# Attention softmax: halvings of both tiles of a pair in one GpSimd operation, and 12 instead of 10 of 16 roundings on VectorE

### Which function is being tuned?

```python
attn = jnp.einsum('bhnd,bhmd->bhnm', q, k) * attn_scale
attn, a_scale = fq_act(attn)            # rounded to 256 levels
# log_int_softmax(attn, a_scale):
x_int = x / sf
x_int = x_int - x_int.max(axis=-1, keepdims=True)
x0_int = jnp.floor(ln2 / sf)            # _int_exp
x_int = jnp.maximum(x_int, n * x0_int)
qf = jnp.floor(x_int / x0_int)          # how often the value is halved
r = x_int - x0_int * qf                 # remainder
exp_int = jnp.maximum(jnp.floor((r * (r + b_int) + c_int) * 2.0 ** (n - qf)), 0.0)
...
ratio = exp_int.sum(axis=-1, keepdims=True) / exp_int
qlog = jnp.clip(round_ln(jnp.round(ratio)), 0.0, 15.0)
out = jnp.einsum('bhnm,bhmd->bhnd', 2.0 ** (-qlog), v)
```

### What does the change do?

GpSimd's halving covers both tiles of the pair (128 x 2048) in place of tile 0 only, and VectorE's halving of tile 1 goes. One semaphore serves both tiles. The set of tiles (16 in a round of eight pairs) whose scores VectorE rounds grows from the eight odd ones and 4 and 12 to the eight odd ones and 2, 6, 10 and 14; ScalarE rounds the rest. GpSimd's halving now waits for one more remainder tile, and ScalarE's rounding waits for its bias every time.

```diff
-            ON_VECTOR = sorted([2 * n + 1 for n in range(GRP)] + [4, 12])
+            ON_VECTOR = sorted([2 * n + 1 for n in range(GRP)] + [2, 6, 10, 14])
...
                     def power(i, n, t, on):
                         m = (n - POW) % 2
-                        g.wait_ge(s_hp, pair(i, n, HLV) + 1)
                         g.wait_ge(s_hv, pair(i, n, POW) + 1)
...
-                        wait_from(g, s_rm, tile(i, n, HLV, 0) - 3)
+                        wait_from(g, s_rm, tile(i, n, HLV, 0) - 2)
                         g.sem_inc(s_seen, 1)
-                        g.tensor_scalar(halv[m][:, 0, :], lev[m][:, 0, :], s(MINV), s(MOFF), ALU.mult, ALU.add
-                                        ).then_inc(s_hp, 1)
+                        g.tensor_scalar(halv[m][:, :, :], lev[m][:, :, :], s(MINV), s(MOFF), ALU.mult, ALU.add
+                                        ).then_inc(s_hv, 1)
...
                     def remainder(i, n, t):
                         m = (n - REM) % GRP
-                        if t == 0:
-                            pe.wait_ge(s_hp, pair(i, n, REM) + 1)
-                        else:
-                            pe.wait_ge(s_hv, pair(i, n, REM) + 1)
+                        pe.wait_ge(s_hv, pair(i, n, REM) + 1)
...
                     def rounded(i, n, t):
                         u, q = divmod(2 * n + t, TPB)
-                        if q < 3:
-                            act.wait_ge(s_nb, i * 2 + u + 1)
+                        act.wait_ge(s_nb, i * 2 + u + 1)
...
                         if on(EXP_):
                             exponent(i, n, 0)
-                        if on(HLV):
-                            m = (n - HLV) % 2
-                            v.wait_ge(s_lev, pair(i, n, HLV) + 1)
-
-                            v.tensor_scalar(halv[m][:, 1, :], lev[m][:, 1, :], s(MINV), s(MOFF), ALU.mult,
-                                            ALU.add).then_inc(s_hv, 1)
                         if on(0):
                             rounded(i, n, 1)
```

More of the change, by code:

```diff
@@ L855, in tower_kernel @@
             s_lev = sem6("s2_levels")
-            s_hp = sem6("s2_halvings_by_gpsimd")
             s_hv = sem6("s2_halvings")
```

### What does the profiler show before the change?

One profiled execution on the slowest core, in us unless ns is written; L12 is line 12 of the kernel. 1 busy time (PEld: TensorE's weight loads), 2 busy tenths in 40 slices (PEclk: granted clock), 3 DMA queues, 4 the chain that ended last, 5 costly groups with the idle time before them and its releaser, 6 DMA issues. The chain is left out here.

```text
span 5167.0 us, 76662 instructions
## 1 busy us (share of the span) xinstructions
PE 4170.7 (81%) x17358; PEld 1615.7 (31%) x17359; DVE 4323.4 (84%) x8540; ACT 3419.9 (66%) x3515; POOL 2031.3 (39%) x2005
## 2 busy tenths in 40 slices
PE   3376787788778888888888888888888626999999
PEld 1122111111112222222222222222222225776678
DVE  6852999999989999999999999999999885435555
ACT  2155444444479999999999999999999832111111
POOL 5000222222245555555555555555555330620045
PEclk9975555555555555555555555555555555999999
DMA  3012000000023333333333333333333315212233
GB/s 57 6 26 49 7 7 7 7 7 7 6 49 81 80 77 81 80 77 81 80 78 80 80 79 79 80 79 78 80 81 77 77 34 160 90 60 77 77 101 97
DMA packets 914558, 324.99 MB, mean 63 GB/s; under 512 B 829109, under 2 KB 900959, under 8 KB 914207
## 3 DMA queue, kind: packets, MB, share of 16 engines
q1 hardware_dynamic: 893000, 283.40, 23.1%
q0 software_dynamic: 21504, 40.93, 3.0%
HBM read 61.52 MB, written 61.36 MB: 24 GB/s over the span
## 5 line engine op out<-in xcount | busy, mean ns | idle before, releaser
L1031 PE MATMUL scp<-st 16*128 16x512 f16 x1536 | 790.2, 615 | 301.9 <-ACT a L1075 168.1
L959 POOL TENSOR_SCALAR pw<-halv 128x1024 int16<-128x1024 f16 x768 | 804.1, 1047 | 537.4 <-DVE halv L1146 326.7
L1121 DVE SCALAR_TENSOR_TENSOR ex<-rem,sc,pw 128x1024 f32<-128x1024 f32 x768 | 978.6, 1274 | 42.5 <-ACT rem L1066 38.6
L1017 PE MATMUL rem<-lev,ident 128*128 128x512 f16 x1536 | 951.3, 619 | 54.8 <-POOL halv L968 31.2
L1018 PE MATMUL rem<-halv,mident 128*128 128x512 f16 x1536 | 973.2, 634 | 0.0
L1084 ACT ACTIVATE ex<-ex,esum 128x1024 f32<-128x1024 f32 x768 | 837.9, 1144 | 0.0
L1066 ACT ACTIVATE rem<-rem,sc 128x1024 f32<-128x1024 f32 x768 | 820.0, 1077 | 20.4 <-PE rem L1018 13.3
L1097 ACT ACTIVATE rat<-ex 128x2048 uint16<-128x2048 f32 x384 | 733.8, 1911 | 19.5
L713 ACT ACTIVATE dab<-sdf 128x1024 f32<-128x1024 f32 x384 | 393.5, 1025 | 510.9 <-PE sdf L691 510.9
L968 POOL TENSOR_SCALAR halv<-lev,sc 128x1024 f16<-128x1024 f16 x384 | 459.1, 1195 | 678.6 <-PE rem L1018 446.7
L1111 DVE TENSOR_SCALAR a<-scp,sc,nbst 128x1024 int16<-128x1024 f32 x480 | 640.9, 1335 | 97.4 <-PE scp L1031 95.9
(11 more groups left out here) (277 smaller groups left out, 5554.8 us busy)
## 6 DMA issues: line engine op xcount, KB each, us to landing
xs_scr<-zero SPq DMA_DIRECT2D x17, 768.0 KB, 6.7
xr<-xs_scr SPq DMA_DIRECT2D x136, 96.0 KB, 1.9
ys_scr<-yo SPq DMA_DIRECT2D x136, 96.0 KB, 1.6
qk_scr<-qk SPq DMA_DIRECT2D x128, 48.0 KB, 1.7
st<-qk_scr SPq DMA_DIRECT2D x96, 64.0 KB, 2.0
st<-qk_scr POOLq DMA_DIRECT2D x96, 64.0 KB, 2.6
trb<-rmu SPq DMA_TRANSPOSE x384, 3.7
x_scr<-xT SPq DMA_DIRECT2D x16, 384.0 KB, 3.5
```

Source lines behind the costliest of these rows:

```text
L959: g.tensor_scalar(pw2[m][:, t, :], halv[m][:, t, :], -128.0, 128.0 * (127 + 1024), ALU.mult, ALU.add).then_inc(s_p, 1)
L1017: pe.matmul(rem[t][:, cs], ident16[:, :], lev[m % 2][:, t, cs], start=True, stop=False)
L1031: ins = pe.matmul(scp[:, c * 512:(c + 1) * 512], stage[u][:, 0, q * P:(q + 1) * P], stage[u][:, 1, c * 512:(c + 1) * 512], start=True, sto ...
L1121: v.scalar_tensor_tensor(out=ex[m][:, t, :], in0=rem[t][:, :], scalar=s(KAPPA), in1=pw2[m][:, t, :].bitcast(BF16), op0=ALU.add, op1=ALU.mu ...
```

### How long did it take before?

| | |
|---|---|
| time, median of 3 runs (lowest to highest) | 5168.87 us (5167.13 to 5169.77) |
| profiled execution, its own time | 5168.69 us |
| its span in the profile | 5167.0 us |
| busy: TensorE, VectorE, ScalarE, GpSimd | 4170.7, 4323.4, 3419.9, 2031.3 us |

### What was predicted before the run?

ScalarE was taken to bound the softmax stage; 5168.9 - 115 = 5054 us if it stays as full, and about 23 us given back makes 5077 us, with a range of 5045 to 5125 us.

### Did it help?

Faster: a run takes 0.92% less time than it did.

| | before | after |
|---|---|---|
| time, median of 4 runs (lowest to highest) | 5168.0 us (5166.63 to 5169.77) | 5120.64 us (5119.34 to 5121.65) |
| span of the profiled execution | 5167.0 us | 5119.6 us |
| busy: VectorE, ScalarE, GpSimd | 4323.4, 3419.9, 2031.3 us | 4242.9, 3316.9, 2351.7 us |

The ratio is 0.9908, with a 95% interval of 0.9891 to 0.9925: 47 us faster. The forecast was 5077 us in a range of 5045 to 5125 us, so the time is inside it, but the gain is half of the 92 us that were forecast.

The account below looks back on a forecast made before the run.

Parts of the forecast that it names:

- ScalarE bounds the stage: Softmax stage of attention, about 2657 us: ScalarE busy for 2573 of 2600 us, VectorE next with 2482.
- VectorE has room for the roundings once its halving is gone: VectorE, softmax stage: takes 128 us of roundings, gives up 220 us of halvings, net 92 us less, so it can follow.
- The longer halving does not show, since the remainder matmuls come a whole step later: GpSimd's halving goes from 1195 ns to about 2.4 us, some 459 us more in all, which its idle time holds.
- Some 23 us are given back: Softmax stage: about 23 us lost to three nearly equal engines and VectorE's two roundings holding up the single score buffer.
- the saving of 115: ScalarE, softmax stage: two of six roundings per eight pairs come off, 96 in all at 1196 ns, 115 us.
- The strongest way to the other side: GpSimd's powers lengthen VectorE's three fp16 passes by 0.2 us each; 7.03 us a pair, 5211 us; chance of slower 0.07.

### Why was the prediction right in direction and twice too large in size?

**The main cause of the outcome.** The kernel became 47 us faster (5168.0 to 5120.64 us) because ScalarE, the fullest engine of the softmax stage, gave 96 roundings to VectorE; it did not become 115 us faster because the halving of both tiles, now one GpSimd operation of 2044 ns, comes too late for the first remainder matmul, and ScalarE, with less work of its own to bridge it, stands idle. With the halving cut to one tile (1195 ns) in the changed kernel, the time was 5047.67 us; with one of GpSimd's two powers cut in its place, 1045 ns a pair against 849 ns on the same engine, it was 5119.77 us.

**ScalarE bounds the stage: right.** It was busy for 989.9 of 1000 us before. With the halving cut to one tile, and so early, it is so again (992.2 of 1000), and then the whole saving appears: 5168 - 5048 = 120 us, against 96 x 1.196 = 115 us by the sum. On that kernel's page ScalarE's busy time is 3305.7 us, 114 us less than before; the rest is idle time that fell a little too.

**VectorE has room for the roundings once its halving is gone: right.** By its share of busy time and 6.92 us a pair it carried 6.60 us a pair; 6.36 us were forecast, and the trace after has 941 us in 147.5 pairs, 6.38 us. The new roundings without the removal of its halving filled VectorE wholly (1000.00 of 1000 us) and took 5140.11 us: 28 us of the gain came without the halving's move, which is needed for the rest, and ScalarE was idle for 31.3 us per 1000 there too; the halving's move alone, with the old roundings, it brought only 10 us (5157.59 us).

**The longer halving does not show, since the remainder matmuls come a whole step later: wrong.** This is the step that failed. In the program they are a step later; in time TensorE stands about half a step ahead of VectorE, whose levels the halving reads. In one step of the changed kernel VectorE's levels end at 2511.14 us, the halving ends at 2513.42, and TensorE begins its next step, with the remainders, at 2513.56, while VectorE begins its own next step only at 2516.87, in a loop of 6.8 us a step. TensorE had been idle for 0.76 us, so it was ready at 2512.80, 1.66 us after the levels. Less the 0.24 and 0.14 us between the operations, 1.28 us were left for the halving: one of 1195 ns just fits, one of 2044 ns is 0.76 us late. The forecast had even counted on a longer one, 2.4 us; it was the path that was wrong and not the price. The page before showed how thin the slack was: with a halving of 1195 ns TensorE's matmuls already waited for it, 31.2 us in all. After the change this wait was 111.8 us, and ScalarE's wait for the remainders went from 13.3 to 75.2 us. The wait alone does not cost time: with the long halving and the old roundings TensorE waited just as long (39.7 us per 1000 against 39.5), ScalarE was idle for only 7.9 us per 1000, and the kernel was 10 us faster than before. It costs once ScalarE has given up the work that covered it.

**Some 23 us are given back: mis-sized, and for the wrong reason.** The forecast took 23 us off the saving of 115; 68 us were lost, 54 of them as ScalarE's idle time in the stage (from 10.1 to 31.0 us per 1000). The other 12 or so are ScalarE's busy time, which fell by 103 us and not 115. Two reasons had been given: VectorE's two roundings in a step hold up the one score buffer, and three engines stand close together. Neither made the loss: both stayed when the halving was cut to one tile (VectorE 960, ScalarE 992, TensorE 921 of 1000 us), and there ScalarE was idle for 7.8 us per 1000. VectorE's wait for the scores did grow with the change, from 31.3 to 58.5 us per 1000, but it was 91.4 with the long halving and the old roundings, where ScalarE stayed full.

**The strongest way to the other side** was that GpSimd's powers, pushed later by the longer halving, run into VectorE's three short 16-bit passes and make each 0.2 us longer. In the changed kernel they did not grow in the mean (ratio bits 739 ns before and 733 after, levels 740 and 743, the transposed weights' pass 667 and 670). The mechanism is real, though: with the halving as two operations of 1195 ns, tile 0 first, the powers ended later, the ratio-bits pass took 1004 ns, 0.27 us a pair more, and the gain was gone (5167.63 us), although the remainder matmuls no longer waited for the halving. The changed kernel has a little of it too: one of its ratio-bits passes took 0.91 us, and with one of the two powers left out their mean is 689 ns. The Trainium skill, SBUF — State Buffer, section "Who interferes with whom", says that a VectorE pass in a 2-port mode and a GpSimd operation exclude each other for the whole instruction, the later one waiting. The trace agrees: a pass of 0.69 us took 1.42 us when it began 0.87 us ahead of the powers' end, and 0.91 us when it began 0.37 us ahead, so both ended about 0.55 us after the powers; meanwhile the exponential, with one of its inputs in PSUM, kept its 1275 ns beside the halving.

**What stays open.** How much of the 47 us that were lost by splitting the halving in two, tile 0 first, is the collision with the ratio-bits pass and how much has another cause was not separated: VectorE's 0.27 us x 384 = 104 us is an upper bound from rows. A split of the halving together with later or shorter powers was not tried. Why the roundings alone ran at 6.83 us a pair is traced only in part. Nor was the loop drawn up as a whole; what is shown is that the halving stands in it.

### What carries over to other kernels?

Ahead of lengthening an operation on an idle engine, look at who waits for it now: if a consumer already waits for it, even for little in total (31 us of 5167 here), the added latency lengthens that wait, however idle the engine is. Distance in steps of a software pipeline is not distance in time, since the engines stand at different points of the loop; read it from the timeline, as the gap between the producer's end and the consumer's start. And a full engine hides such waits: taking work off it lets them out, so the removed work is gained in full only where those waits are removed as well (47 us here with the long halving, 120 us with half of it left out).

### What did the runs show of the hardware?

GpSimd's halving took 1195 ns for 1024 columns and 2044 ns for 2048: the second 1024 columns cost 849 ns, so an operation carries about 1195 - 849 = 346 ns that merging saves (an estimate from these two lengths). That is more than I had expected when I wrote 2.4 us for the merged one, and the form with two operations was slower by 47 us, though that form also let the remainders start at another moment. VectorE's operations also cost less in sequence than their records last, as these two of the kernel before show (0.46 us from one start to the next, against 0.54 recorded):

```profile
2507.64 0.54 DVE L1146 TENSOR_SCALAR halv<-lev,sc 128x1024 f16<-128x1024 f16 x1
...
2508.10 1.33 DVE L1111 TENSOR_SCALAR a<-scp,sc,nbst 128x1024 int16<-128x1024 f32 x1
```

So adding the mean of an operation overstates what it costs a full engine: 6.60 + 0.33 = 6.93 us a pair were expected for the roundings alone, and that kernel ran at about 6.83 (1000 us over 146.5 pairs). A wait of VectorE on GpSimd can hide in the same records: its ratio-bits pass lasts 0.69 us undisturbed and up to 1.42 us beside GpSimd's powers, and counts as busy all the while.
